# Routing of the second batch three items sooner, its norm on ScalarE, and context transfers from one queue

### What is the reference?

```python
scores = sigmoid(x @ router_w.T)
s = scores + bias[None, :]
group_score = top_k(s.reshape(-1, 4, 4), 2)[0].sum(-1)       # the best two of four groups
masked = where(emask_of_top_2_groups, s, -1.0)
topk_idx = top_k(masked, 4)[1]
tw = take_along_axis(scores, topk_idx, axis=1)
tw = 2.5 * tw / (tw.sum(-1, keepdims=True) + 1e-20)
combine = (one_hot(topk_idx, 16) * tw[..., None]).sum(1)
y = einsum('etf,efd->etd', silu(h) * u, down_w)              # every expert on every token
routed = einsum('etd,te->td', y, combine)
```

### Which lines change?

Four things are altered. All transfers of context and denominators are issued by SyncE, denominators first (before, GpSimd issued the denominators). In the projections VectorE waits for the context only after the reciprocal. In the expert stage the norm of batch 1 is applied by ScalarE at items 21 and 22 instead of by VectorE. The router's matmuls take two steps instead of four, and VectorE begins the routing after item 27 instead of 30.

```diff
-        def store_heads(eng, i, first, target, stored):
+        def store_context(eng, i):
...
+            for first, target, stored in ((1, denT, sem("den_stored")), (0, ctxT, sem("ctx_stored"))):
+                for tile in range(NH2):
...
+                    eng.dma_start(target[...], o_all[...]).then_inc(stored, 16)
...
-                store_heads(sp, i - 1, 0, ctxT, sem("ctx_stored"))
+                store_context(sp, i - 1)
...
-            store_heads(sp, 1, 0, ctxT, sem("ctx_stored"))
+            store_context(sp, 1)
...
-            store_heads(sp, 3, 0, ctxT, sem("ctx_stored"))
+            store_context(sp, 3)
...
-                yield LAG + 1
-                store_heads(pool, 0, 1, denT, sem("den_stored"))
...
-            store_heads(pool, 1, 1, denT, sem("den_stored"))
...
-            store_heads(pool, 2, 1, denT, sem("den_stored"))
...
-            pool.wait_ge(sem("comb_ps"), NH2)
-            store_heads(pool, 3, 1, denT, sem("den_stored"))
...
+            def norm_applied(h):
+                act.wait_ge(sem("norm_known"), 2)
+                for t in range(h * TC, (h + 1) * TC):
+                    last = nc.scalar.activation(xn[:, TB + t, :], x[:, TB + t, :], ACT.Identity, bias=nmr[:, t:t + 1],
+                                                scale=rstd[:, t:t + 1])
+                last.then_inc(sem("xn_ready", "moe", 1, h), 1)
...
+                if q in (21, 22):
+                    norm_applied(q - 21)
...
-                if q == 30:
+                if q == 27:
                     router_tanh(1, 5)
...
-                dve.wait_ge(sem("ctx_stored"), 16 * STORES * (i + 1))
                 dve.wait_ge(sem("den_stored"), 16 * STORES * (i + 1))
                 for h in range(NH2):
                     half = slice(h * HALF, (h + 1) * HALF)
                     step(nc.vector.reciprocal(denT[:, half], denT[:, half]))
+                    dve.wait_ge(sem("ctx_stored"), 16 * STORES * (i + 1))
...
                 power_known()
-                for h in range(NH2):
-                    for t in range(h * TC, (h + 1) * TC):
-                        last = nc.vector.tensor_scalar(xn[:, TB + t, :], x[:, TB + t, :], mv[:, t, 0:1], rstd[:, t:t + 1],
-                                                       ALU.subtract, ALU.mult)
-                    last.then_inc(sem("xn_ready", "moe", 1, h), 1)
+                dve.sem_inc(sem("norm_known"), 1)
+                for _ in range(4):
                     yield
-                yield
-                yield
                 for h in range(NH2):
                     low_input("moe", 1, h, (5, 6)[h])
                     yield
-                for _ in range(5):
+                for _ in range(2):
                     yield
                 for _ in route(1):
                     yield
...
                 yield
-                yield
-                for _ in router(1, 5):
-                    yield
+                for n, _ in enumerate(router(1, 5)):
+                    if n % 2:
+                        yield
                 for _ in range(EA):
                     yield
```

More of the change, by code:

```diff
@@ L319, in store_heads @@
             quarters = QUARTERS[CAUSAL[LAYER[i]]]
[L320 to L323, removed]
+            for first, target, stored in ((1, denT, sem("den_stored")), (0, ctxT, sem("ctx_stored"))):
+                for tile in range(NH2):
+                    one, two = (quarters.index((tile, block)) for block in range(2))
+                    eng.dma_start(target[:, :].rearrange("p (f q) -> p f q", q=QUARTER)[:, one:two + 1:two - one, :],
+                                  o_all[2 * VW * tile + first:2 * VW * (tile + 1):V_STEP, :, :]).then_inc(stored, 16)
         @block.sync
@@ L1143, in last_chain @@
                     yield
+                dve.wait_ge(sem("den_stored"), 16 * STORES * (i + 1))
                 dve.wait_ge(sem("ctx_stored"), 16 * STORES * (i + 1))
-                dve.wait_ge(sem("den_stored"), 16 * STORES * (i + 1))
                 for h in range(NH2):
```

### What did one profiled run look like?

How to read it: one execution, slowest core, us unless ns; L and a number is a source line. 1 busy time by engine, 2 the same in 40 slices (tenths; PEclk the granted TensorE clock), 3 DMA queues, 4 the chain that set the end, 5 groups by cost and what they waited for, 6 DMA issues and landing times.

```text
span 714.5 us, 11829 instructions
## 1 busy us (share of the span) xinstructions
PE 621.7 (87%) x4348; PEld 281.2 (39%) x4348; DVE 385.8 (54%) x933; ACT 511.1 (72%) x634; POOL 239.2 (33%) x269
## 2 busy tenths in 40 slices
PE   3299899999994789999998989999989999699994
PEld 1123323334432113322211223211367687488882
DVE  2851521485696562452620747700199958877673
ACT  2398789896683699689899998999834554344552
POOL 5443633331134010220300003700146654266653
PEclk9689999999998799999999999999999999899997
DMA  5230011500003400000012550000100000000000
GB/s 160 69 112 2 2 45 33 163 2 1 1 3 98 134 7 1 1 1 1 0 46 71 146 177 1 1 1 1 47 13 1 1 0 1 0 16 15 2 16 15
DMA packets 18580, 25.15 MB, mean 35 GB/s; under 512 B 3352, under 2 KB 10392, under 8 KB 18520
## 3 DMA queue, kind: packets, MB, share of 16 engines
q1 hardware_dynamic: 17016, 21.07, 10.3%
q0 software_dynamic: 640, 2.10, 1.1%
q10 hardware_dynamic: 864, 1.20, 0.7%
HBM read 6.40 MB, written 1.05 MB: 10 GB/s over the span
## 4 chain that ended last, share of the span: by engine, by line
PE 48%; issue 19%; DVE 14%; ACT 13%; POOL 3%; DMA 1%; DVEq 0%; POOLq 0%; ACTq 0%
PE ps L1356 15%; ACT prob L620 12%; PE ps L1331 8%; PE ps L1389 4%; PE ps L1390 4%; PE ps L1391 4%; PE ps L1427 2%; PE ps L1430 2%; PE ps L1428 2%; PE ps L1434 2%; DVE h L949 2%; DVE h L916 1%; POOL h_lo L427 1%; PE ps L1284 1%; PE ps L1253 1%
## 5 line engine op out<-in xcount | busy, mean ns | idle before, releaser
L620 ACT ACTIVATE prob<-ps 128x1024 f32<-128x1024 f32 x400 | 382.1, 1032 | 47.4 <-PE ps L1331 46.4
L1356 PE MATMUL ps<-prob,v_cur 128*32 128x256 f32 (+2 forms) x2304 | 237.7, 479 | 10.6 <-issue 7.7
L1331 PE MATMUL ps<-qaug,kaug 64*128 64x512 bf16 (+3 forms) x896 | 156.9, 370 | 45.3 <-DMA qaug<-shT 20.9
L427 POOL TENSOR_TENSOR h_lo<-h,h_hi 128x512 fp32r<-128x512 f32 x78 | 103.3, 1325 | 122.9 <-ACT h_hi L643 81.9
L1331 PEld LDWEIGHTS ps<-qaug,kaug 64*128 64x128 bf16 x896 | 38.7, 93 | 228.9 <-ACT prob L620 170.6
L447 POOL TENSOR_SCALAR_AFFINE_SELECT prob<-prob 128x256 f32<-128x256 f32 x128 | 55.3, 452 | 123.7 <-ACT prob L620 122.6
L636 ACT ACTIVATE gate_act<-ps 128x512 f32<-128x512 f32 x72 | 43.3, 601 | 73.8 <-PE ps L1391 73.8
L1356 PEld LDWEIGHTS ps<-prob,v_cur 128*32 128x32 f32 x2304 | 51.6, 108 | 82.4 <-issue 67.8
L874 DVE COPY o_all<-ps 128x512 f32<-128x512 f32 x19 | 13.1, 690 | 125.2 <-PE ps L1356 125.2
L1389 PE MATMUL ps<-xT_hi,moe_hi 128*128 128x512 f32 x144 | 58.2, 404 | 5.4 <-DVE h L916 4.8
L949 DVE TENSOR_TENSOR h<-gate_act,ps 128x512 f32<-128x512 f32 x72 | 49.2, 685 | 24.1 <-PE ps L1391 20.7
(11 more groups left out here) (170 smaller groups left out, 695.3 us busy)
## 6 DMA issues: line engine op xcount, KB each, us to landing
kaug<-kpart SPq DMA_DIRECT2D x48, 96.0 KB
qaug<-qpart SPq DMA_DIRECT2D x48, 96.0 KB
moe_raw<-in_moe SPq DMA_DIRECT2D x18, 192.0 KB, 3.9
ctxT<-o_all SPq DMA_DIRECT2D x8, 256.0 KB, 3.4
denT<-o_all POOLq DMA_DIRECT2D x8, 256.0 KB, 4.8
kaug<-kpart SPq DMA_DIRECT2D x24, 64.0 KB
x<-in_x SPq DMA_DIRECT2D x2, 512.0 KB, 5.8
out<-x SPq DMA_DIRECT2D x4, 256.0 KB, 2.3
```

The lines of the kernel that those rows point to most:

```text
L427: nc.gpsimd.tensor_tensor(h_lo[:, r, :], h_32[:, r, :], h_hi[:, r, :].bitcast(F32), ALU.subtract)\
L620: nc.scalar.activation(prob[:, g % RING, :, :], ps[:, 2 * (g % SB):2 * (g % SB) + 2, :], ACT.Exp, scale=SCALE[LAYER[i]]).then_inc(sem("exp ...
L1331: last = nc.tensor.matmul(ps[:, buf + a, col:col + count], kaug[half, p, kt * P:(kt + 1) * P], qaug[half, p, first:first + count], start=T ...
L1356: last = nc.tensor.matmul(ps[j:j + VW, O_BANK, col:col + count], v_cur[:, (PAIRS * i + p) % 3, kt, a, :], prob[:, (BASE[i] + p * n + chunk ...
```

### How long did it take before?

| | |
|---|---|
| time, median of 3 (range) | 715.41 us (715.16 to 715.45) |
| the profiled execution: own time | 716.28 us |
| the profiled execution: span | 714.5 us |
| mean granted TensorE clock | 0.966 |
| busy: PE, ACT, DVE, POOL | 621.7, 511.1, 385.8, 239.2 us |
| chain that ended last | PE 48%, issue 19%, DVE 14%, ACT 13%, POOL 3% |

### What was predicted before the run?

Expert stage taken as bound by TensorE while VectorE follows, by VectorE while batch 1 is routed. Gains 1.3 + 0.3 + 1.7 = 3.3 us; likeliest case a little lower, 711.8 us, range 709.7 to 714.7.

### What happened to the run time?

About level: a run takes 0.27% less time than it did.

The changed kernel takes 713.19 us (median of 8 runs, 712.37 to 713.99), the kernel before 715.28 us (8 runs, 714.88 to 715.46): ratio 0.9973, 95% interval 0.9963 to 0.9982, so about 2.1 us less (1.3 to 2.6 us by the interval).

The account below looks back on a forecast made before the run.

Parts of the forecast that it names:

- The shorter wait: Expert stage, end of batch 1's routing: starting the routing three items sooner shortens TensorE's wait, net about 1.3 us.
- the clock: Behind the wait for batch 1's routing: the shorter hole probably keeps TensorE's clock up, 2.4 us at chance 0.7, 1.7 us.
- the norm: Expert stage: the norm's eight VectorE instructions of 0.34 us go to ScalarE, gaining 0.3 us.
- three items' idle VectorE time: Three items before 590 us: the earlier routing uses VectorE's idle time there, about 2.9 us.
- 2.0 us of waits at the end: Around item 37's product: TensorE still waits about 1.3 us for the copies, then some 0.7 us for that product.
- TensorE's idle time there, 0.56 us: In the 14 us stretch with the norm, TensorE idles only 0.56 us, so the gain was put at 0.3 us.
- The transfers from SyncE: Denominators arrive sooner, but no TensorE wait for them shows before, so nothing gained.

### Why the prediction came out as it did

The forecast was 711.8 us, within 709.7 to 714.7 us; measured were 713.19 us, 2.1 us below the 715.28 us of before. The direction and the range held, but not the sum behind them. The shorter wait, put at 1.3 us, did not come at all; the clock came in full (2.2 us behind the wait) where 1.7 us of it had been counted, and the norm brought 0.6 us where 0.3 us had been counted. That two smaller misses went the other way and made up for part of it is luck.

**The main cause of the gain is TensorE's clock.** Before, TensorE stood idle 2.75 us for the routing of the second batch. Behind that wait its matmuls of 512 columns started 0.43 us apart until 627.8 us, the 1.2 GHz level, and 0.23 us apart, the 2.4 GHz level, from then on; the granted clock of the 27 us behind was 0.91. With the routing begun sooner that wait is spread over the items ahead of it, none waits longer than 1.4 us, the granted clock behind is 1.00, and the time from the first spread matmul of batch 1's weights to the Silu of item 41 falls from 8.54 to 6.38 us. Two runs isolate it. The kernel before with eleven unused matmuls put into the wait, nothing else moved, took 712.82 us, 2.5 us less, with the stretch from the Silu of item 26 to that spread as long as ever (41.63 against 41.62 us). With the routing alone moved the kernel took 713.85 us, 1.4 us less (interval 0.7 to 2.0 us), and that stretch was no shorter either (42.00 us). The Trainium skill, page "TensorE: Matmul & The Clock Gate", section "What's actually happening", says that the throttled level is the default and that activity releases it; these traces agree, 0.43 us for a matmul behind the wait and 0.23 us once it was filled. The forecast put the clock at 2.4 us with a chance of 0.7, and the size came. Its reason was a shorter wait; what the traces show is a wait spread out, as TensorE's waits for VectorE in the stretch, that for the copy at its end aside, still sum to 5.5 us (6.1 us before).

**The step that failed is the shorter wait, put at a net 1.3 us.** The forecast held that three items' idle VectorE time, about 2.9 us, would be used, and that 2.0 us of waits at the end would take part of it back. These two terms give 0.9 us, not the 1.3 us that it states, but that is not where it failed. The first half came: VectorE's waits for the items' matmuls fell by 7.8 - 5.1 = 2.7 us. But the stretch from the Silu of item 26 to the first spread was 42.01 us, 0.4 us longer than the 41.62 us before. The overlooked step is TensorE's order. VectorE had the routing ready at 614.4 us, but TensorE's transposes of the weights came only behind item 36, at 618.8 us, so VectorE waited 3.84 us for them and TensorE then 0.93 us for the copy, as before. What the spread waited for had passed from the routing to the place of the transposes, which the change left alone. With the transposes put behind item 35 as well, the kernel took 711.26 us, the stretch 40.84 us, and the wait before the spread was gone.

**The norm on ScalarE was put at 0.3 us and brought 0.6 us.** With the routing put back and the norm and transfers kept, the kernel took 714.65 us, 0.6 us less than before (interval 0.1 to 1.4 us). The six items around the norm took 15.60 to 15.61 us in all three traces with the norm on ScalarE, and 16.20 to 16.25 us in all three with it on VectorE. The forecast was bounded by TensorE's idle time there, 0.56 us, and that bound hides part of the loss. Before, three matmuls in the norm's items started at 570.78, 571.23 and 571.57 us, 0.45 and 0.34 us apart where full speed is 0.23, so 0.33 us were lost; but the first is shown as busy for 0.39 us and the second for 0.50 us, and only 0.06 us appear as idle. After, that loss is gone. Starts of matmuls are a better measure of such losses than busy time.

**The transfers from SyncE were put at nothing.** No run changes them alone. They did bring the denominators sooner: VectorE's two long waits for them fell from 8.2 and 7.1 us to 4.2 and 4.1 us. But the traces show no gain from it. Three of the four sets of transfers lie ahead of the expert stage, and the start of its item 0 does not sort by them: 512.48, 512.62 and 513.56 us in the traces with all transfers on SyncE, 512.53, 513.24 and 513.57 us in those without; a gain smaller than this scatter of 1.1 us would not show. Items 0 to 20, with the last set, take 50.71 against 50.68 us.

Moving the routing (1.4 us alone) and the rest (0.6 us without it) add up to 2.0 of the 2.1 us of the whole change.

### What carries over to other kernels?

A side chain that passes back and forth between two engines gets shorter only if every step of it moves: after moving the start, look in the new trace for the step that now waits, here the transposes. A long idle wait of TensorE can cost its length and then the slow matmuls behind it, here another 2.5 us behind a wait of 2.75 us. Spreading the wait out, or filling it with matmuls that nobody needs, won that second cost back here without making the stretch shorter. Read the clock of the stretch behind a wait before pricing the wait, and which engine sets the pace there: slow matmuls cost time only where the others wait for them.

### What did the runs show of the hardware?

The same wait did not always end the same way. With the routing put back, TensorE waited 1.61 us for VectorE ahead of item 37's gate and ran the next matmuls at 0.43 us a piece:

```profile
610.91 0.67 PE L1388 MATMUL ps<-xT_hi,moe_hi 128*128 128x512 f32 x1 [1.61 <-DVE h L920]
611.38 0.63 PE L1389 MATMUL ps<-xT_lo,moe_hi 128*128 128x512 f32 x1
611.80 0.63 PE L1390 MATMUL ps<-xT_hi,moe_lo 128*128 128x512 f32 x1
```

In the kernel before, at the same place and after the same 1.61 us, they ran at 0.23 us:

```profile
611.47 0.50 PE L1389 MATMUL ps<-xT_hi,moe_hi 128*128 128x512 f32 x1 [1.61 <-DVE h L916]
611.81 0.40 PE L1390 MATMUL ps<-xT_lo,moe_hi 128*128 128x512 f32 x1
612.04 0.39 PE L1391 MATMUL ps<-xT_hi,moe_lo 128*128 128x512 f32 x1
```

So a wait of that length may or may not cost the clock. In the first of these executions the granted clock was 0.50 from 611.2 to 614.4 us, yet the stretch from item 26 to the spread took 41.63 us as before (41.62 us): the slow matmuls came out of TensorE's next wait for the routing, 2.22 us where it had been 2.75 us, and cost nothing.

The clock did not fall within the long wait but behind it. In the kernel before the granted clock was 1.00 until 621.0 us, while TensorE did the eight transposes that follow the 2.75 us wait (620.09 to 621.14 us), and 0.50 from 621.2 to 627.8 us. The 0.93 us wait behind the transposes is not enough for that: it stands in the run with the long wait filled too, and there the granted clock stayed at 1.00.

The changed kernel's runs spread over 1.6 us, and its three longest (713.93 to 713.99 us) are those with the lowest mean clock, 0.969. Its waits in the routing are not shown to be the reason. The traced execution with the routing alone moved is one of the longest of its kernel (714.70 us) and has a mean clock of 0.969 as well; its granted clock is 1.00 throughout the expert stage from 512 to 700 us, and low only ahead of it, as from 20 to 40 us (0.59) and from 220 to 240 us (0.71), where the changed kernel's trace has 0.66 and 0.68. What makes these executions longer stays open.

Some of VectorE's small routing steps take 0.29 us alone and more than four times that when they start beside a GpSimd instruction. In the kernel after (timeline, both engines):

```profile
607.18 0.29 DVE L1068 TENSOR_TENSOR ctxT<-ctxT 128x128 f32<-128x128 f32 x1
607.36 1.29 POOL L428 TENSOR_TENSOR h_lo<-h,h_hi 128x512 fp32r<-128x512 f32 x1 [2.33 <-ACT h_hi L638]
607.51 1.29 DVE L1069 TENSOR_TENSOR ctxT<-ctxT 128x128 f32<-128x128 f32 x1
```

The second, of the same shape, ends at 608.80 us, 0.15 us behind GpSimd's instruction (608.65 us). The same line takes 0.29 us at 445.81 us, in the routing of the first batch, where GpSimd has no instruction beside it. The Trainium skill, page "GPSIMD Engine Reference", section "1. Specifications", says that the two engines share their SBUF interfaces, with contention for VectorE instructions that have two SBUF inputs; the trace agrees, 1.29 against 0.29 us.
